# Storing y in two halves per tile, loading x one step behind the store, and a private buffer for the scaled x

### Which function is being tuned?

```python
def _gn(v, G=32, eps=1e-5):            # group norm per image over 32 groups of channels
    ...
def _L0_conv_ref(x, Wq, bq, Mk, Mv, bv, gamma, beta):
    idn = x
    q = jnp.einsum('bhwc,dc->bhwd', x, Wq) + bq
    attn = jnp.einsum('bnc,kc->bnk', q.reshape(b, h * w, c), Mk)
    attn = jax.nn.softmax(attn, axis=1)                      # over the 4096 tokens
    attn = attn / (EPS_L1 + attn.sum(axis=2, keepdims=True)) # over the 128 slots
    out = jnp.einsum('bnk,ck->bnc', attn, Mv) + bv
    out = (out - mean) * jax.lax.rsqrt(var + EPS_BN) * gamma + beta   # mean, var over all tokens
    out = out.reshape(b, h, w, c) + idn
    return jnp.where(out > 0, out, LEAK * out)

x = x + _L0_conv_ref(_gn(x), Wq, bq, Mk, Mv, bv, gamma, beta)
```

### What was edited?

Six things change:

- y of a tile is stored by two DMAs of 512 KB (rows of 4 KB) instead of one of 1 MB (rows of 8 KB), each behind the wait for its own half.
- X2_AHEAD goes from 8 to 11: the load of tile g + 11 goes into the slot of tile g - 1 and waits for the store of tile g - 1.
- `xr` has a buffer of its own and no longer lies in `stage`, so GpSimd waits neither for the last spill of attention nor for the Gram matrix before it scales x of tiles 0 and 1. The scale it multiplies by is spread and copied two matmul steps after the last x tile's logits instead of after the first pass. The `stage` area freed holds 8 instead of 4 of the 22 attention slots.
- The shift of the logits (`lshift`, `lbias`) is computed for two images by one set of matmuls with two columns.
- Wq is loaded after x tile 7 instead of between x tiles 1 and 2, and its product with Mk is computed in steps 8 and 9 instead of 5 to 8.
- The code that spreads the scale of image 0 moves in PE's, ScalarE's and GpSimd's order accordingly.

```diff
-A2_MAIN = 18
-A2_SLOTS = A2_MAIN + 4
+A2_MAIN = 14
+A2_SLOTS = A2_MAIN + 8
...
-X2_AHEAD = 8
+X2_AHEAD = 11
...
+        xr = sb("xr", [P, 2, 4, CC])
...
-        xr = stage[:, 1, :].rearrange("p (s t c) -> p s t c", s=2, t=4)
...
             for i in range(1, STAGE):
-                if i == 2:
-                    sp.dma_start(WqS, Wq.rearrange("(d p) c -> p d c", p=P)).then_inc(wq_loaded, 16)
                 sp.dma_start(stage[:, i, :], x_st[i]).then_inc(x_loaded[i], 16)
...
+                if n == SB - 1:
+
+                    sp.dma_start(WqS, Wq.rearrange("(d p) c -> p d c", p=P)).then_inc(wq_loaded, 16)
...
-                for i in range(g, g + GROUP):
-                    q = i % X_SLOTS
-                    for h in range(2):
-                        sp.wait_ge(y_ready[h], i + 1)
-                    sp.dma_start(y_st[i], ring[:, q, :]).then_inc(y_stored[q], 16)
+                q = g % X_SLOTS
+                for h in range(2):
+                    sp.wait_ge(y_ready[h], g + 1)
+                    sp.dma_start(y_st[g][:, 2 * h * C:2 * (h + 1) * C], ring[:, q, 2 * h * C:2 * (h + 1) * C]).then_inc(y_stored[q], 16)
                 for n in range(g + X2_AHEAD, g + X2_AHEAD + GROUP):
                     if X_SLOTS <= n < NS:
                         q = n % X_SLOTS
-                        sp.wait_ge(y_stored[q], 16 * (n // X_SLOTS))
+                        sp.wait_ge(y_stored[q], 32 * (n // X_SLOTS))
                         sp.dma_start(ring[:, q, :], x_st[n]).then_inc(x2_loaded[q], 16)
...
-            pool.wait_ge(late_spilled, 16 * LATE_ATTN)
-            pool.wait_ge(gram_done, NS)
             scale_x(0)
+            scale_x(1)
             pool.wait_ge(var_b_ready, 1)
...
-            scale_x(1)
             add_constant(0)
             add_constant(1)
...
                 b = batch_at(s, 3)
-                if b is not None:
+                if b is not None and b % 2:
+
                     pe.wait_ge(shift_ready, b + 1)
                     for c in range(CH):
-                        mm = pe.matmul(lshift_p, AT[:, c, :], shift[:, b, c:c + 1], start=(c == 0), stop=(c == CH - 1))
+                        mm = pe.matmul(lshift_p, AT[:, c, :], shift[:, b - 1:b + 1, c], start=(c == 0), stop=(c == CH - 1))
                     mm.then_inc(lshift_ready, 1)
...
+                if s == NS + LAG_LOGITS:
+
+                    pe.wait_ge(rstd_ready, B)
+                    pe.wait_ge(lbias_ready, B // 2)
+                    for c in range(CM):
+                        mm = pe.transpose(spread_p(0)[:, c * P:(c + 1) * P], rstd[:, 0, CM + c:CM + c + 1].to_broadcast([P, P]),
+                                          ident[:, :])
+                    mm.then_inc(r_psum, 1)
```

More of the change, by code:

```diff
@@ L168, in gated_attention_kernel @@
         gmean_p, gvar_p, dev_p, sq_p = (misc[:, 8 * i:8 * i + CH] for i in range(4))
-        lshift_p = misc[:, 32:33]
+        lshift_p = misc[:, 32:34]
         mean_p = misc[:, 40:40 + CH]
@@ L314, in attn_done, with spread_p @@
             return (attn_ready, n + 1) if late(n) is None else (attn_ready_act, late(n) + 1)
-        def T_p(b):
+        def spread_p(b):
             return misc[:, CC:2 * CC] if b == 0 else aux_b[:, CC:2 * CC]
@@ L321, in attn2_slot @@
             q = n % A2_SLOTS
-            return attn2[:, q, :] if q < A2_MAIN else stage[:, 2, (q - A2_MAIN) * 4 * K:(q - A2_MAIN + 1) * 4 * K]
+            return attn2[:, q, :] if q < A2_MAIN else stage[:, 1 + (q - A2_MAIN) // 4, (q - A2_MAIN) % 4 * 4 * K:((q - A2_MAIN) % 4 + 1) * 4 * K]
         def loads(sem_list, n):
@@ L396, in _ @@
             for q in range(X_SLOTS):
-                sp.wait_ge(y_stored[q], 16 * ((NS - q + X_SLOTS - 1) // X_SLOTS))
+                sp.wait_ge(y_stored[q], 32 * ((NS - q + X_SLOTS - 1) // X_SLOTS))
         @block.gpsimd
@@ L541, in _ @@
                     setup1()
-                if 5 <= s < 5 + CH:
-                    setup2(s - 5)
+                if SB <= s < SB + 2:
+                    setup2(2 * (s - SB))
+                    setup2(2 * (s - SB) + 1)
                 if s == 10:
@@ L560, in _ @@
                     pe.wait_ge(chan_ready, b + 1)
-                    if b >= 1:
-                        pe.wait_ge(lbias_ready, b)
+                    if b >= 2:
+                        pe.wait_ge(lbias_ready, b // 2)
                     pe.matmul(gmean_p, gavg[:, :], chan[:, :, 0], start=True, stop=True).then_inc(gmean_ready, 1)
                 b = batch_at(s, 3)
-                if b is not None:
+                if b is not None and b % 2:
                     pe.wait_ge(shift_ready, b + 1)
                     for c in range(CH):
-                        mm = pe.matmul(lshift_p, AT[:, c, :], shift[:, b, c:c + 1], start=(c == 0), stop=(c == CH - 1))
+                        mm = pe.matmul(lshift_p, AT[:, c, :], shift[:, b - 1:b + 1, c], start=(c == 0), stop=(c == CH - 1))
                     mm.then_inc(lshift_ready, 1)
@@ L642, in weights @@
                 if b == 0:
-                    pe.wait_ge(r_bc_ready, 1)
+                    pe.wait_ge(*attn_done(NS - 1))
                 else:
@@ L650, in spread_scale @@
             def spread_scale(b):
[L652 to L656, removed]
+                pe.wait_ge(Wc_lo_ready, b + 1)
                 for c in range(CM):
-                    mm = pe.transpose(aux_b[:, CC + c * P:CC + (c + 1) * P], rstd[:, b, CM + c:CM + c + 1].to_broadcast([P, P]),
+                    mm = pe.transpose(spread_p(b)[:, c * P:(c + 1) * P], rstd[:, b, CM + c:CM + c + 1].to_broadcast([P, P]),
                                       ident[:, :])
@@ L667, in spread_constant @@
                 for c in range(CM):
-                    mm = pe.transpose(T_p(b)[:, c * P:(c + 1) * P], Tcol[:, b, CM + c:CM + c + 1].to_broadcast([P, P]),
+                    mm = pe.transpose(spread_p(b)[:, c * P:(c + 1) * P], Tcol[:, b, CM + c:CM + c + 1].to_broadcast([P, P]),
                                       ident[:, :])
@@ L724, in channel_side @@
                       .then_inc(q_filled, 1)
-            spread_scale(0)
             turn_attn(0)
@@ L845, in _ @@
                                    ACT.Copy).then_inc(attn_hi_ready, 1)
+                if s == NS + LAG_LOGITS:
+                    act.wait_ge(logits_ready, NS)
+                    act.wait_ge(r_psum, 1)
+                    act.activation(r_bc[:, 0, :], spread_p(0), ACT.Copy).then_inc(r_bc_ready, 1)
                 n = tile_at(s, LAG_XSPLIT)
@@ L862, in copy_scale @@
                     act.wait_ge(xr_scaled, SB * (b - 1))
-                if b == 0:
-                    act.wait_ge(logits_ready, NS)
-                act.activation(r_bc[:, b % 2, :], aux_b[:, CC:2 * CC], ACT.Copy).then_inc(r_bc_ready, 1)
+                act.activation(r_bc[:, b % 2, :], spread_p(b), ACT.Copy).then_inc(r_bc_ready, 1)
             def copy_constant(b):
@@ L871, in copy_constant @@
                     act.wait_ge(xr_ready, SB * (b - 1))
-                act.activation(T_bc[:, b % 2, :], T_p(b), ACT.Copy).then_inc(T_bc_ready, 1)
+                act.activation(T_bc[:, b % 2, :], spread_p(b), ACT.Copy).then_inc(T_bc_ready, 1)
             def copy_attnT(i):
@@ L893, in leaky @@
                 act.activation(bank, bank, ACT.Prelu, alpha=LEAK).then_inc(tok_leaky[h], 1)
-            copy_scale(0)
             act.wait_ge(turned, NS)
@@ L976, in _ @@
                     dve.wait_ge(nmax_ready, SB * (b + 1))
-                    dve.wait_ge(lbias_ready, b + 1)
+                    dve.wait_ge(lbias_ready, b // 2 + 1)
                     dve.tensor_scalar(nmax_b[:, b % 2, :], nmax[:, b % 2, :], lbias[:, b % 2:b % 2 + 1], None, ALU.subtract,
@@ L1050, in _ @@
                 b = batch_at(s, 3)
-                if b is not None:
-                    dve.wait_ge(lshift_ready, b + 1)
-                    dve.tensor_tensor(lbias[:, b % 2:b % 2 + 1], bias0[:, :], lshift_p, ALU.subtract).then_inc(lbias_ready, 1)
+                if b is not None and b % 2:
+                    dve.wait_ge(lshift_ready, b // 2 + 1)
+                    dve.tensor_tensor(lbias[:, :], bias0[:, :].to_broadcast([P, 2]), lshift_p, ALU.subtract).then_inc(lbias_ready, 1)
                 n = tile_at(s, LAG_XSPLIT)
```

### Where does the old version spend its time?

How to read it: one execution, slowest core, us unless ns; L and a number is a source line. 1 busy time by engine, 2 the same in 40 slices (tenths; PEclk the granted TensorE clock), 3 DMA queues, 4 the chain that set the end, 5 groups by cost and what they waited for, 6 DMA issues and landing times.

```text
span 1520.6 us, 27318 instructions
## 1 busy us (share of the span) xinstructions
PE 1455.3 (96%) x9619; PEld 1233.8 (81%) x9619; DVE 1239.7 (82%) x2276; ACT 1033.5 (68%) x1665; POOL 1275.3 (84%) x726
## 2 busy tenths in 40 slices
PE   6899999999999999999998999999999999999996
PEld 6677777778777787777677999999888888888895
DVE  5678888888888888888776888888888878888785
ACT  4678877888778887788664666666555555555564
POOL 0469999989999899999866999998888888888895
PEclk9999999999999999999999999999999999999998
DMA  9656666666666666665587999999999999999996
GB/s 345 222 208 226 224 216 229 219 225 221 218 231 218 227 216 222 228 219 205 191 286 248 367 423 423 422 422 423 423 423 423 423 423 423 423 423 421 424 424 276
DMA packets 98278, 473.38 MB, mean 311 GB/s; under 512 B 10320, under 2 KB 16992, under 8 KB 48992
## 3 DMA queue, kind: packets, MB, share of 16 engines
q1 hardware_dynamic: 98144, 471.65, 79.6%
HBM read 303.83 MB, written 167.77 MB: 310 GB/s over the span
## 4 chain that ended last, share of the span: by engine, by line
PE 62%; SPq 24%; DMA 7%; DVE 2%; issue 1%; POOL 1%; ACT 1%; POOLq 0%; DVEq 0%; ACTq 0%
PE ps L585 14%; PE ps L554 14%; PE ps L592 12%; SPq L385 9%; SPq L390 8%; SPq L395 6%; DMA out_dram<-ring 5%; PE ps L618 4%; PE ps L610 4%; PE ps L711 2%; PE ps L699 2%; DMA ring<-in_x_dram 1%; PE ps L721 1%; PE ps L723 1%; PE ps L722 1%
## 5 line engine op out<-in xcount | busy, mean ns | idle before, releaser
L480 POOL TENSOR_TENSOR stage<-ring,r_bc 128x1024 f32<-128x1024 f32 x128 | 307.0, 2398 | 84.5 <-DMA ring<-in_x_dram 48.8
L1029 DVE BATCH_NORM_STATS2 bnst<-ring 128x6 f32<-128x512 f32 x512 | 316.2, 680 | 52.9 <-ACT ring L796 52.4
L488 POOL TENSOR_TENSOR stage<-stage,T_bc 128x1024 f32<-128x1024 f32 x128 | 306.5, 2395 | 12.6 <-ACT T_bc L872 1.7
L448 POOL TENSOR_TENSOR x_hl<-ring,x_hl 128x1024 fp32r<-128x1024 f32 x123 | 292.6, 2379 | 27.2 <-ACT x_hl L851 27.2
L1136 DVE TENSOR_TENSOR ring<-ps,ring 128x1024 f32<-128x1024 f32 x256 | 300.6, 1215 | 3.5 <-ACT ps L893 1.4
L893 ACT ACTIVATE ps<-ps 128x512 f32<-128x512 f32 x256 | 149.0, 582 | 196.6 <-DVE ps L1130 196.4
L796 ACT ACTIVATE ring<-ps 128x1024 f32<-128x1024 f32 x256 | 248.2, 1021 | 49.7 <-PE ps L554 48.1
L1130 DVE TENSOR_TENSOR ps<-ps,stage 128x512 f32<-128x512 f32 x256 | 177.2, 697 | 116.0 <-POOL stage L488 62.7
L554 PE MATMUL ps<-ident,stage 128*128 128x128 f32 x2048 | 249.7, 276 | 11.2 <-DMA stage<-in_x_dram 8.9
L592 PE MATMUL ps<-x_hl,A_hl 128*128 128x512 f32 x768 | 249.4, 460 | 3.8 <-POOL A_hl L463 3.8
L887 ACT ACTIVATE stage<-ps,Tcol,rstd 128x512 f32<-128x512 f32 x256 | 188.4, 782 | 85.8 <-PE ps L723 85.7
(11 more groups left out here) (140 smaller groups left out, 2652.0 us busy)
## 6 DMA issues: line engine op xcount, KB each, us to landing
stage<-in_x_dram SPq DMA_DIRECT2D x128, 1024.0 KB, 5.0
ring<-in_x_dram SPq DMA_DIRECT2D x128, 1024.0 KB, 21.7
out_dram<-ring SPq DMA_DIRECT2D x128, 1024.0 KB, 21.7
attn_spill<-attn SPq DMA_DIRECT2D x117, 256.0 KB, 2.2
attn<-attn_spill SPq DMA_DIRECT2D x108, 256.0 KB, 20.4
stage<-attn_spill SPq DMA_DIRECT2D x20, 256.0 KB, 20.4
attn_spill<-stage SPq DMA_DIRECT2D x11, 256.0 KB, 4.0
ring<-in_L_conv_Wq_dram SPq DMA_DIRECT2D x1, 1024.0 KB, 8.4
```

The lines of the kernel that those rows point to most:

```text
L448: pool.tensor_tensor(x_hl[:, n % 3, 1, :, :].rearrange("p c n -> p (c n)"), ring[:, n % X_SLOTS, (CH - XSPLIT) * ST:CH * ST], x_hl[:, n % ...
L480: pool.tensor_tensor(xr[:, i % 2, :, :], xt, r_bc[:, b % 2, :].unsqueeze(1).to_broadcast([P, 4, CC]), ALU.mult).then_inc(xr_scaled, 1)
L488: pool.tensor_tensor(xr[:, i % 2, :, :], xr[:, i % 2, :, :], T_bc[:, b % 2, :].unsqueeze(1).to_broadcast([P, 4, CC]), ALU.add).then_inc(xr ...
L1029: ins = dve.bn_stats(bnst[:, s // SB % 2, c, s % SB, :], ring[:, s % X_SLOTS, c * ST:(c + 1) * ST])
```

### How fast was the old version?

| | before |
|---|---|
| median time | 1521.47 us |
| time of the profiled execution | 1522.34 us |
| its span | 1520.6 us |
| TensorE matmul busy | 1455.3 us (96%) |
| GpSimd busy | 1275.3 us (84%) |
| VectorE busy | 1239.7 us (82%) |
| ScalarE busy | 1033.5 us (68%) |
| DMA packets, bytes | 98278, 473.38 MB |
| one load of x in the second pass (128 of them) | 1024 KB, median 21.7 us from issue to landing |
| one store of y (128 of them) | 1024 KB, median 21.7 us from issue to landing |
| one load of attention in the second pass (128 of them) | 256 KB, median 20.4 us from issue to landing |

### What was expected?

TensorE was taken to bound the first pass and the DMA engines the second, at 423 GB/s. The sum was 1521.5 - 7.4 - 9 - 4 - 4 - 1 + 6 = 1502 us, range 1490 to 1516.

### What happened to the run time?

New time over old: 1.0102, so slower.

The change makes the kernel slower: 1537.11 us (median of 9 runs, 1529.12 to 1542.89) against 1521.47 us (9 runs, 1519.65 to 1522.29), a ratio of 1.0102 with a 95% interval of 1.0081 to 1.0123. The profiled execution took 1538.18 us, with a span of 1536.4 us. The spread is wider too: these runs of before lie within 3 us (19 later ones within 7 us), those of after within 14 us.

What follows compares the result with a forecast made beforehand.

Steps and rivals of the forecast that it cites:

- What bounds the second pass: Second pass, from about 850 us: DMA engines bound it at 423 GB/s, 5.58 us a tile; TensorE alone some 5.1 us.
- SyncE's wait for the store just issued: Second pass, slower case: DMA queue runs dry each step, or packets cost five times; 0.28 us a tile, near 1532 us; slower 0.09.
- The cost of the 4 KB rows: Second-pass stores: 8 more packets per DMA engine and tile add 0.05 us a tile, about 6 us in all.
- the 3% behind it: Second pass: estimate that some 3% of a tile's 5.58 us is the cost of its 24 packets per engine.
- The holes at the start and the end: Second pass: x three tiles earlier fills the start, 7.4 us, and lets last stores drain at full rate, about 9 us.
- Between the passes: Between the passes: GpSimd's guess no longer waits behind a scaling, VectorE's bn_o no longer takes 2.30 us; about 4 us gained.
- the shift's matmuls: TensorE, nearly full: 128 short matmuls become 64, at about 0.12 us each 7.6 us, of which 4 counted.
- Wq out of the way of x tile 2: Loads of Wq and x tile 2: moving Wq out of the way gives about 1 us.

### Why the prediction failed

The forecast was 1502 us, faster by 20 us; the measured time is 1537 us, slower by 16 us.

**What bounds the second pass: right.** The DMA engines do. Every kernel of the study ends when they have moved the same bytes, and their rate decides.

**The step that failed: SyncE's wait for the store just issued was put at nothing in the sum, and it is the main cause of the measured time. The load of x one step behind the store leaves the DMA queue too shallow.** Of the load of x three tiles earlier (X2_AHEAD, here called the lag, from 8 to 11) the sum took only the gain, 7.4 and 9 us. But SyncE issues in one order. To load tile g + 11 it must wait for the store of tile g - 1 to land, and meanwhile it issues nothing. What is then in the queue behind that store is one tile's work, 2.36 MB or 5.6 us at 423 GB/s, and it must last for the rest of the store's way to its semaphore, for the new issues and for the unequal progress of 16 engines. It does not: from 1100 to 1480 us the rate was 393 GB/s instead of 423, 27 us lost, some 20 of them against the 415 GB/s that the same stores gave with the lag at 8. With the lag put back from 11 to 8 tiles alone, the kernel took 1518.17 us at 415 GB/s instead of 1537.11. With 10, 1515.74 us. With 11 kept and the load of attention merely issued before the wait, so that 256 KB more were queued, it took 1515.28 us (408 GB/s, and 411 to 418 up to 1400 us). And with the store in one DMA of 8 KB rows and 11 kept it took 1544.34 us at 390 GB/s, so the rows are not the reason. The prediction had named this ("SyncE's wait for the store just issued let the DMA queue run dry") but as its other side, with a chance of 0.09.

A row of before gives a first measure of the room, stores near the start of the pass with little else queued:

```profile
L385 SPq DMA_DIRECT2D out_dram<-ring x9: 337/338/338, 824.3 to 865.0; - x9
...
DMA to landing us min/median/max: 4.4/4.9/9.1
```

Of the 4.4 to 4.9 us from issue to landing, 2.5 us are the transfer of 1 MB at 423 GB/s. So with 5.6 us queued behind the store an estimate leaves 3.2 to 3.7 us by which the engines may be apart before the first of them has nothing left. In before they are 0.8 us apart at the start of the pass and 15.4 us beyond 1400 us, measured between the first and the last of the 16 semaphore updates of a load of x. In after they stay 3.6 us apart, and the first update comes 5.1 us after the issue, near the 4.4 us of a load of the first pass, which finds the engines idle. In before it takes 8.3 us even from 1300 to 1400 us.

The Trainium skill, "DMA: Bandwidth & Descriptors", section "Anatomy of one DMA", says that DMA engines do not wait on semaphores: the issuing sequencer does, before dispatch, and the engines just consume their queues. This case agrees: one wait in SyncE's order, 213.0 us in 64 times from 1100 to 1480 us, held back all loads and stores behind it.

That engines stand still shows only in part, since their share stays near 1. From 1100 to 1480 us fewer than 16 packets were under way at once for 8.9% of the time in after, against 0.0% in before and 0.6% with the lag at 8 and halves; that is about 3 us of full work missing. The rest of the 20 us lies in packets that took longer: 8170 packets of 8 KB, 29 ns more each in the mean than with the lag at 8 and halves, are 15 us on each of 16 engines. Means in ns by packet size, from 1100 to 1480 us, worked out from the DMA packet records of the traces:

```
kernel                          2 KB   4 KB   8 KB   8 KB packets over 400 ns
before                            84      -    310   0.2%
rest of the change, ahead 8       85      -    310   0.2%
halves, ahead 8                   84    160    318   3.5%
halves, ahead 10                  84    159    322   4.3%
halves, ahead 11, attn first      84    160    329   4.8%
after (halves, ahead 11)          88    159    346   9.8%
whole store, ahead 11             89      -    335   6.5%
before, first pass (200-600)      89      -    367   15.6%
```

The median of 8 KB packets is 309 ns in every row. Only some of them are long, and they are long where the queue is short; the last row is the first pass, where the engines run out of work between tiles (a share of 0.62 and 223 GB/s in 100 to 780 us). That a packet is recorded long because it follows an empty queue fits these rows, but is inferred.

**The cost of the 4 KB rows, about 6 us: right in total, not per tile.** With the lag at 8, the halves alone cost 1518.17 - 1511.52 = 6.7 us. Medians of 159 and 309 ns give 2 x 159 - 309 = 9 ns for each packet added; with the added completion packet of 9 ns that is 9 x 9 = 81 ns per tile and engine, where 0.05 us was estimated; the rates say 0.11 us a tile (2.36 MB at 415 instead of 423 GB/s). Over 128 tiles that would be 10 to 14 us. About half of it did not show, and the likely reason is that the halves also fill part of the holes (414 GB/s in 1480 to 1500 us against 289 with whole stores). So the total came out near 6 us partly by luck, as the 3% behind it was a guess.

**The holes at the start and the end, 7.4 and 9 us: filled, but worth little.** The rate from 830 to 855 us rose from a mean of 296 GB/s to 406, and the end ran at 417. Yet where the queue stayed deep enough, with halves and the lag at 10, going from 8 to 10 brought 2.4 us. There the DMA engines were full from about 830 to 1505 us at 403 to 418 GB/s, so there was nothing left to gain but rate. The sum had counted the holes at 423 GB/s and the packets' cost apart, and the hole at the end as if compute alone made it. Part of it is the drift of the DMA engines: of the last store of before, 15 of the 16 semaphore updates come 3.7 to 3.8 us after the issue and the last one after 9.3 us, so some 5.5 us of the end are the work that one engine was behind. Starting x earlier does not bring these back.

**Between the passes, 4 us, and 5 us from the shift's matmuls (4) and Wq out of the way of x tile 2 (1): right in kind.** With store and lag put back and all the rest kept, the kernel took 1511.52 us, 9.8 us less than before (ratio 0.9927). The profiles show it by stage. From the copy of the Gram matrix, which ends the first pass, to the first addition of the second pass before took 17.34 us and after 13.76 us: 3.6 us gained. From TensorE's transposes of x tile 16 to those of tile 127 before took 653.9 us, after 650.6 us, and the kernel with store and lag put back 650.5 us: 3.3 us gained, as the shift's halved matmuls should give. What is left is the start: the transposes of tile 16 begin at 73.9 us before, at 74.4 us in after and at 69.5 to 71.5 us in the six other kernels, though all have the same first pass. In after the loads of 10 to 20 us ran at 360 GB/s and the granted clock of 40 to 60 us was 0.91, against 417 GB/s and 1.00 with store and lag put back. So this part, about 1 us in the sum, was between -0.5 and 4.4 us in single profiles; what decides it stays open.

The steps between the measured medians are: less 9.8 us (the rest of the change), plus 6.7 (halves at a lag of 8), plus 18.9 (lag 8 to 11 with halves), from 1521.3 to 1537.1 us. They add up by construction. The profiles put the last step at 15.8 us in the second pass (723.9 against 708.1 us) and 4.6 us ahead of it, most of that the slower start of the one profile of after.

### What carries over to other kernels?

In a queue whose issuer also waits, count the bytes that stand behind the DMA waited for. They must cover what is left of that DMA's way to its semaphore, the next issues, and the distance between the fastest and the slowest DMA engine, which here grew to 15 us in 600 us. Else earlier loads cost more than they bring. The first and the last of a DMA's 16 semaphore updates show that distance. A saturated pass gains nothing from fetching earlier once its holes are filled (2.4 us from a lag of 8 to one of 10); before moving a wait, put whatever needs no wait ahead of it, as exchanging two issues brought 22 us here. And look at GB/s rather than the busy share: 393 and 423 GB/s both read 1.01 to 1.02.

### What was not expected of the hardware?

- The edge is sharp: loading x one tile later (2.36 MB more queued) or 256 KB more moved the time by 21 to 22 us, while the step from a lag of 8 to 10 with halves moved it by 2.4 us.
- Near the edge the run-to-run spread grows: 14 us for the kernel after, 12 us with whole stores and the lag at 11, 10 us with whole stores and the lag at 10, 3 to 7 us with the lag at 8.
- With the lag at 11 two stores of 512 KB did not take longer than one of 1024 KB, and may take less (1537.11 against 1544.34 us; the intervals of the ratios overlap slightly), though they carry more packets. Why was not settled: in the profiles a whole store lands a median of 10.9 us after its issue and a half 9.0 us, which would let the wait end earlier, but no run isolates it.
- The 16 DMA engines do not keep step under a full queue: in before the first and the last of them were 0.8 us apart at the start of the second pass and 15.4 us beyond 1400 us, and one engine alone ended the kernel 5.5 us late. Which engine it is, and why, no trace here tells.
- In the kernel after, the fall of the rate was gradual, from 415 GB/s in 900 to 1000 us to 393 beyond 1100. The gap between the engines was near its limit by then (3.0 us, later 3.6), so the drift fits the fall, but how it turns into lost rate stays open.
